# Laying out the embedding attention's score operands through HBM, one iteration ahead

**Profiler page.** The page is one execution under the profiler, slowest core; times in us unless marked ns, Lnnn a source line. Parts: engine busy times, 40 slices in busy tenths (PEclk is TensorE's granted clock), DMA queues, the critical chain, the costliest instruction groups (busy, mean ns, idle before and its releaser), DMA issues.

```text
span 1682.2 us, 33066 instructions
## 1 busy us (share of the span) xinstructions
PE 1470.0 (87%) x10193; PEld 1145.5 (68%) x10193; DVE 856.4 (51%) x2276; ACT 742.1 (44%) x1484; POOL 368.5 (22%) x1184
## 2 busy tenths in 40 slices
PE   4689898989898989898989999998989693999898
PEld 3467676768686767676777777777777472566565
DVE  3254656565656565656665656565656352121121
ACT  3445454555545454545454545464636240211211
POOL 3111122222222222222213132222222211011011
PEclk9799999999999999999999999999999875999999
DMA  5200000000000000000000000000000202222420
GB/s 148 78 1 8 7 14 6 13 6 11 6 7 6 8 6 8 6 8 6 8 6 14 0 14 0 14 0 14 0 14 0 61 2 87 71 75 70 141 73 1
DMA packets 39952, 42.83 MB, mean 25 GB/s; under 512 B 13781, under 2 KB 34769, under 8 KB 39920
## 3 DMA queue, kind: packets, MB, share of 16 engines
q1 hardware_dynamic: 34176, 30.69, 6.1%
q0 software_dynamic: 5744, 11.73, 2.6%
HBM read 30.95 MB, written 16.91 MB: 28 GB/s over the span
## 4 chain that ended last, share of the span: by engine, by line
PE 55%; issue 13%; DVE 11%; POOL 10%; DMA 4%; ACT 3%; POOLq 2%; SPq 1%; DVEq 0%; ACTq 0%
PE bank L1220 7%; PE bank L1005 7%; PE bank L1264 7%; PE bank L1120 7%; PE bank L1073 4%; PE bank L1088 4%; PE bank L1045 4%; PE bank L1024 3%; DMA scaled<-in_L_ffn_b_dram 3%; PE bank L1063 2%; DVE stats L735 2%; PE bank L998 2%; POOL corr L456 2%; POOL corr L455 2%; POOL corr L454 2%
## 5 line engine op out<-in xcount | busy, mean ns | idle before, releaser
L759 DVE TENSOR_REDUCE blockmax<-bank 128x2 f32<-128x512 f32 (+1 forms) x512 | 313.7, 622 | 221.9 <-PE bank L1045 118.5
L580 ACT ACTIVATE prob<-bank 128x512 f32<-128x512 f32 (+1 forms) x512 | 273.9, 542 | 302.3 <-PE bank L1073 150.5
L1045 PE MATMUL bank<-KS_tok,QS_tok 128*128 128x256 f32 x512 | 130.4, 345 | 55.1 <-DVE blockmax L759 54.4
L1045 PE MATMUL bank<-KS_att,QS_att 128*128 128x128 f32 (+1 forms) x512 | 145.6, 346 | 4.1 <-DVE blockmax L759 4.1
L1045 PEld LDWEIGHTS bank<-KS_tok,QS_tok 128*128 128x128 f32 x512 | 85.2, 205 | 88.6 <-DVE blockmax L759 70.3
L695 ACT ACTIVATE hid<-bank,mb_sb 128x512 f32<-128x512 f32 x64 | 44.0, 687 | 206.1 <-PE bank L1252 206.1
L1220 PE MATMUL bank<-feats,w_sb 128*128 128x256 f32 x512 | 127.9, 393 | 1.1 <-ACT feats L678 1.1
L572 ACT ACTIVATE negmaxT<-bank 4x256 fp32r<-4x256 f32 (+1 forms) x128 | 53.0, 414 | 169.5 <-PE bank L1053 169.5
L1024 PE MATMUL bank<-identr,xq_parts 128*128 128x128 f32 x800 | 105.4, 257 | 21.5 <-ACT xq_parts L619 11.5
L1066 PE MATMUL bank<-negmaxT,identr 128*128 128x512 f32 x256 | 121.3, 474 | 2.7 <-ACT negmaxT L572 0.4
L1120 PE MATMUL bank<-w_sb,hid 128*128 128x256 f32 x512 | 121.5, 381 | 1.0 <-issue 1.0
(11 more groups left out here) (198 smaller groups left out, 2749.1 us busy)
## 6 DMA issues: line engine op xcount, KB each, us to landing
w_sb<-in_L_ffn_W_dram SPq DMA_DIRECT2D x8, 1024.0 KB, 6.9
expert_slots<-h1b POOLq DMA_DIRECT2D x1, 4160.0 KB
xe<-expert_slots SPq DMA_DIRECT2D x8, 520.0 KB, 3.7
out_dram<-h2row SPq DMA_DIRECT2D x16, 256.0 KB, 2.2
feats<-in_L_ffn_W_dram SPq DMA_DIRECT2D x4, 1024.0 KB, 5.9
mw<-in_L_ffn_W_dram SPq DMA_DIRECT2D x4, 1024.0 KB, 8.7
w_sb<-in_L_tok_w_dram SPq DMA_DIRECT2D x2, 1024.0 KB, 10.7
scaled<-in_L_ffn_b_dram SPq DMA_DIRECT2D x8, 128.0 KB, 7.4
```

The lines of the kernel that those rows point to most:

```text
L580: act.activation(prob[:, g % 2, r, a:], bank[2 + h % 2][:, a:], ACT.Exp, scale=SCALE).then_inc(probs, 1)
L759: dve.tensor_reduce(dst, src, AX_X, ALU.max).then_inc(maxed, 1)
L1045: ins = pe.matmul(tile[:, col:col + keys], QS[s][:, h // 2, t * P:(t + 1) * P], KS[s][:, h // 2, h % 2, 0:keys], start=True, stop=not causal)
```

**Timings so far.**

| | before |
|---|---|
| time, median of 3 | 1680.88 us (1677.37 to 1681.17) |
| the profiled execution | 1683.98 us, span 1682.2 us |
| TensorE (PE) busy | 1470.0 us, 87% |
| VectorE (DVE) busy | 856.4 us, 51% |
| ScalarE (ACT) busy | 742.1 us, 44% |
| GpSimd (POOL) busy | 368.5 us, 22% |
| granted TensorE clock, mean share of full | 0.949 |
| moved by DMA | 42.83 MB, 25 GB/s |

**Computes.**

```python
x = emb[V]                                    # (16, 256, 256)
qh = x.reshape(B, S, num_heads, hd)           # 16 heads of 16
scores = jnp.einsum('bqhd,bkhd->bhqk', qh, qh) / jnp.sqrt(jnp.float32(hd))
attn = jax.nn.softmax(scores, axis=-1)
ctx = jnp.einsum('bhqk,bkhd->bqhd', attn, qh).reshape(B, S, D)
x1 = _layernorm(x + ctx @ w_o, gamma1, beta1)
h = _layernorm(x1 + (jax.nn.relu(x1 @ w1 + b1) @ w2 + b2), gamma2, beta2)
...
h = h + causal_attention(_layernorm(h))
h = h + routed_ffn(_layernorm(h))
```

**Modification.** The tile xq_parts is gone for the embedding attention (a four-place q_parts stays for the causal one). GpSimd copies the gathered rows of the next sequence into xp with the features reordered (parity of the head, feature in the head, pair of heads). TensorE turns that tile once, four matmuls into bank 7 in slot 36. ScalarE copies the bank, rounded, to high_x, and VectorE writes the rest to low_x; these use the tiles of normed_h2 and normed_h1. SyncE stores both in a scratch in HBM (two transfers), then loads them from there into QS and KS of the embedding attention (16 transfers in two halves of the heads), once the scores of the current sequence are done. The masked halves of KS are cleared once at the start. TensorE waits for the half that a head needs. ScalarE's normalisations that write normed_h1 and normed_h2 wait for the stores.

```diff
-TOK_BANK, TOK_LEFT = [7, 6, 7, 7, 7, 7, 7, 6], [0, 0, 1, 3, 4, 5, 6, 2]
...
-TOK_TURN_SLOT = [36, 38, 39, 44, 46, 48, 49, 51]
...
+    split_dram = nc.dram_tensor("split_x", [2, 2, HD, NB, S], F32).ap()
...
-        xq_parts = sb("xq_parts", [P, T, NB, 5, 2 * HD], F32R)
+        q_parts = sb("q_parts", [P, T, NB, 4, 2 * HD], F32R)
...
-        KS = {s: sb(f"KS_{s}", [P, NB, 2, S], F32R) for s in ("tok", "att")}
+        KS = dict(tok=sb("KS_tok", [P, 2, NB, S], F32R), att=sb("KS_att", [P, NB, 2, S], F32R))
...
+        xp, high_x, low_x = scaled, normed_h2[:].bitcast(F32R), normed_h1[:].bitcast(F32R)
...
+        PARTED = 2 * DMA
+        STACKED = 8 * DMA
...
+            def part(i):
+                for level, (tile, ready) in enumerate(((high_x, high_ready), (low_x, low_ready))):
+                    after_apart(sp, ready, count(i, 0, 1, 1))
+                    sp.dma_start(split_dram[level].rearrange("r d b q -> (d b) r q"), tile[:].bitcast(F32)
+                                 ).then_inc(x_parted, DMA)
+
+            def stack():
+                for half in range(2):
+                    b0, b1 = half * NB // 2, (half + 1) * NB // 2
+                    for r in range(2):
+                        for level in range(2):
+                            places = slice(r * 64 + level * 32, r * 64 + level * 32 + 32)
+                            src = split_dram[level, r, :, b0:b1, :].rearrange("d (a b) q -> d a (b q)", a=1)
+                            sp.dma_start(QS["tok"][places, b0:b1, :].rearrange("p b q -> p (b q)").bitcast(F32),
+                                         src.to_broadcast([HD, 2, (b1 - b0) * S])).then_inc(x_stacked[half], DMA)
+                    for r in range(2):
+                        for level in range(2):
+                            places = slice(r * 64 + level * 32, r * 64 + level * 32 + 32)
+                            src = split_dram[:, r, :, b0:b1, :].rearrange("l d b q -> d l (b q)")
+                            sp.dma_start(KS["tok"][places, r, b0:b1, :].rearrange("p b q -> p (b q)").bitcast(F32), src
+                                         ).then_inc(x_stacked[half], DMA)
+
+            part(0)
+            sp.wait_ge(x_parted, PARTED)
+            sp.wait_ge(keys_cleared, 1)
+            stack()
 
...
+                if on[0]:
+                    part(i + 1)
+                    after_apart(sp, x_parted, count(i, 0, PARTED, 2 * PARTED))
+                    after_apart(sp, scores, run_count("tok", i, H, H))
+                    stack()
...
+            def order(i):
+                after_apart(pool, gathered, count(i, 0, T * DMA, T * DMA))
+                after_apart(pool, x_turned, count(i, 0, 1, 0))
+                for t in range(T):
+                    ins = pool.tensor_copy(xp[:, t].rearrange("p (r d j) -> p r d j", r=2, d=HD),
+                                           xg[:, t].rearrange("p (j r d) -> p r d j", r=2, d=HD))
+                ins.then_inc(x_ordered, 1)
+
...
+            pool.memset(KS["tok"][:].bitcast(F32), 0.0).then_inc(keys_cleared, 1)
+            order(0)
...
-                    after_apart(pool, x_split, count(i, 0, 1, 1))
+                    after_apart(pool, x_ordered, count(i, 0, 1, 1))
...
+                if tok:
+                    order(i + 1)
...
-            act.wait_ge(x_split, 1)
-            repeat(xq_parts, ((1, 4), (2, 3), (1, 0)), x_parts)
-            for m in range(0, 2 * G, 2):
-                stack("tok", 0, m, TOK_BANK[m])
+            act.wait_ge(vec_const, N_FIRST)
+            def split_x(i):
+                after(act, x_turned, count(i, 0, 1, 1))
+                after(act, x_parted, count(i, 0, PARTED, 0))
+                leave(high_x[:], 7).then_inc(high_ready, 1)
+
+            split_x(0)
...
+                        after(act, x_parted, count(i, 0, PARTED, PARTED))
...
-                    if n == 35 and tok:
-                        after(act, x_split, count(i, 0, 1, 2))
-                        repeat(xq_parts, ((1, 4), (2, 3), (1, 0)), x_parts)
+                    if n == 36 and tok:
+                        split_x(i + 1)
...
-                    if n in TOK_TURN_SLOT and tok:
-                        m = TOK_TURN_SLOT.index(n)
-                        if m % 2 == 0:
-                            stack("tok", i + 1, m, TOK_BANK[m])
...
             def split(dst, src, who):
-                a = 1 if dst is xq_parts else 0
+                a, b = (0, 2) if dst is q_parts else (0, 1)
                 flat, src = dst[:].rearrange("p t b l w -> p (t b) l w"), src[:].rearrange("p t (b w) -> p (t b) w", b=NB)
                 link(dve.tensor_copy(flat[:, :, a, :], src))
-                dve.tensor_tensor(flat[:, :, a + 1, :], src, flat[:, :, a, :].bitcast(F32),
+                dve.tensor_tensor(flat[:, :, b, :], src, flat[:, :, a, :].bitcast(F32),
                                   ALU.subtract).then_inc(who, 1)
+
+            def split_x(i):
+                after(dve, high_ready, count(i, 0, 1, 1))
+                after(dve, x_parted, count(i, 0, PARTED, 0))
+                dve.tensor_tensor(low_x[:], bank[7].rearrange("p (c q) -> p c q", c=C2), high_x[:].bitcast(F32),
+                                  ALU.subtract).then_inc(low_ready, 1)
 
...
-                    if n == 34 and tok:
-                        after(dve, gathered, count(i, 0, T * DMA, 2 * T * DMA))
-                        if att:
-                            after(dve, turned["att"], count(i, 1, 2 * G, 2 * G))
-                        split(xq_parts, xg, x_split)
...
+                    if n == 37 and tok:
+                        split_x(i + 1)
...
+            def operands_ready(s, i, h):
+                if s == "tok":
+                    after(pe, x_stacked[h // 8], count(i, 0, STACKED, STACKED))
+                    return
+                for turn_of in (2 * (h // 4), 2 * (h // 4) + 1):
+                    turn_left(pe, s, i - 1 if s == "att" else i, 0, turn_of)
...
-            pe.wait_ge(x_parts, 1)
-            for m in range(2 * G):
-                turn_parts("tok", 0, m, TOK_BANK[m], TOK_LEFT[m])
+            pe.wait_ge(vec_const, N_FIRST)
+            pe.wait_ge(x_ordered, 1)
...
-                    if n in TOK_TURN_SLOT and tok:
-                        m = TOK_TURN_SLOT.index(n)
-                        if m == 0:
-                            after(pe, x_parts, count(i, 0, 1, 2))
-                        if m == 3 and routed:
+                    if n == 36 and tok:
+                        after(pe, x_ordered, count(i, 0, 1, 2))
+                        turn(7, xp, x_turned)
+                    if n == SLOTS - 1:
+                        if tok:
+                            after(pe, low_ready, count(i, 0, 1, 2))
+                        if routed:
                             after(pe, ranks_read, count(i, 2, 1, 1))
-                        if m == 7:
-                            after(pe, relu_act, count(i, 0, 2, 2))
-                        turn_parts("tok", i + 1, m, TOK_BANK[m], TOK_LEFT[m])
                     if n == 42 and tok:
...
```

More of the change, by code:

```diff
@@ L56 @@
 ATT_BANK, ATT_LEFT = [7, 5, 6, 7, 5, 6, 7, 5], [0, 0, 0, 1, 2, 3, 4, 5]
-TOK_BANK, TOK_LEFT = [7, 6, 7, 7, 7, 7, 7, 6], [0, 0, 1, 3, 4, 5, 6, 2]
 ATT_TURN_SLOT = [22, 23, 24, 25, 26, 27, 28, 29]
-TOK_TURN_SLOT = [36, 38, 39, 44, 46, 48, 49, 51]
 DOWN_SLOT = [0, 2, 4, 5]
 UP = [(43, 6), (45, 5), (47, 6), (49, 5)]
-STEADY_VECTOR = 41
+STEADY_VECTOR = 40
 STEADY_POOL = 55
@@ L209, in lm_tower_kernel @@
         pool_late = sem("pool_late")
+        keys_cleared = sem("keys_cleared")
         vec_const = sem("vec_const")
@@ L230, in lm_tower_kernel @@
         ctx_normed = {s: sem(f"ctx_normed_{s}") for s in ("tok", "att")}
-        turned = {s: sem(f"turned_{s}") for s in ("tok", "att")}
-        stacked = {s: (sem(f"stacked_k_{s}"), sem(f"stacked_q_{s}")) for s in ("tok", "att")}
+        turned = dict(att=sem("turned_att"))
+        stacked = dict(att=(sem("stacked_k_att"), sem("stacked_q_att")))
+        x_stacked = [sem("x_stacked0"), sem("x_stacked1")]
+        x_ordered, x_turned, x_parted = sem("x_ordered"), sem("x_turned"), sem("x_parted")
+        high_ready, low_ready = sem("high_ready"), sem("low_ready")
         values_ready = {s: sem(f"values_ready_{s}") for s in ("tok", "att")}
         gathered = sem("gathered")
-        x_split, x_parts = sem("x_split"), sem("x_parts")
         ctxnT_turned = sem("ctxnT_turned")
@@ L321, in run_count, with ring_count, probs_count @@
             return i * (2 * per) + ((-1 if s == "tok" else 0) * per + c)
+        def ring_count(s, i, per, c):
+            return run_count(s, i, per, c)
+        def probs_count(s, i, c):
+            return run_count(s, i, H, c)
         def first_run(i, per, c):
@@ L345, in experts @@
                 body(E // 2 - 1, k, k == 0)
+        N_FIRST, N_CONST = 8, 10
         block = ctx.enter_context(nc.Block())
@@ L497, in iteration @@
                                    ).then_inc(scattered, DMA)
```

(91 more changed lines are left out.)

**Estimate beforehand.** TensorE was taken to bound the steady loop. Per iteration, net 3.6 us of turns and a 0.70 us copy, less about 1 us, were put at 3.2 us, 51 over 16; 1681 - 51 + 5 = 1635 us, range 1608 to 1666.

**After the run.** Run time stayed within half a per cent, down by 0.36%.

| | before | after |
|---|---|---|
| time, median of 20 runs each | 1679.8 us (1675.2 to 1684.5) | 1673.5 us (1666.9 to 1680.8) |
| ratio after / before | | 0.9964, 95% interval 0.9952 to 0.9975 |
| span of the profiled execution | 1682.2 us | 1673.7 us |

What follows compares the result with a forecast made beforehand.

Steps and rivals of the forecast that it cites:

- 3.2 us for each of 16 iterations: Balance of the removed and added TensorE work, the removed copy and the longer wait: 51 us saved over 16 iterations.
- TensorE sets the time in the steady loop, so work taken from its queue is nearly worth its own time.: Steady loop: TensorE waits for little, so its removed work counts nearly fully; ScalarE's and VectorE's only through waits it ends.
- TensorE's 5.0 us of waiting for row maxima: Steady loop, over two iterations (160 us): TensorE waits 5.0 us for VectorE's row maxima.
- The eight turns cost 4.2 us, 0.53 us each.: Embedding parts, each iteration: removing eight turns, 32 small matmuls, saves 4.2 us of TensorE; one added turn leaves net 3.6 us.
- a copy of 0.70 us: One copy of turned parts, in the chain of waits with 0.70 us, goes too.
- Three removed turns filled a wait, which grows by about 1 us.: Ahead of the feed-forward turn: three removed turns filled the wait for its normalisation, which grows by about 1 us.
- The transfers stay hidden; if they do not, about 1715 us.: Store and loads: about 12 us for the first half, hidden; otherwise scores wait some 5 us each iteration; slower given 0.09.
- The start costs perhaps 5 us more.: Before the first scores: ordering, turn, split, store and load in series are not hidden, perhaps 5 us more.

**Why the prediction was wrong.**

The prediction was 1635 us, 46 us less, by 3.2 us for each of 16 iterations; the steady iterations gave 0.42 us each. **The main cause is in two halves: the removed turns were worth 1.6 us an iteration in TensorE's queue and not 3.2 us, and 1.2 us of that was given back because the lengthened idle time ahead of the feed-forward turn (TensorE's four transposes of the normalised features) let TensorE's clock fall to half in 10 of 14 iterations, at 1.55 us for most of the falls.** With twelve dummy matmuls put into that idle time the falls there vanished, and the changed kernel took 1661.0 instead of 1673.5 us.

- *"TensorE sets the time in the steady loop, so work taken from its queue is nearly worth its own time."* Wrong for at least a third of the loop. Of 82.6 us, 28.4 us (the down-projection to the normalised input h1 of the causal attention, 19.2 us, of which the first 2 us are still TensorE's, and the attention's output to the feed-forward turn, 9.1 us) end with a chain of small dependent operations on VectorE and GpSimd, and a further 15.0 us do so in part. The two stretches did not shrink in the changed kernel. With two instead of three Newton steps for each inverse deviation on GpSimd, and TensorE's work untouched, the kernel before took 1615.6 instead of 1678.8 us, and these two stretches gave 3.0 and 0.55 us an iteration, the 15.0 us 0.5 us. This is how such a chain looks in the chain of waits, here after the change (start, length, engine and line):

```profile
585.25 0.20 POOL corr L506
585.63 0.20 POOL corr L507
586.01 0.20 POOL corr L508
586.39 0.20 POOL rstd_y L509
```

A step takes 0.20 us and the next starts 0.38 us after it; twelve such steps and two more stand in each normalisation. The prediction took TensorE's 5.0 us of waiting for row maxima as the price of the maxima. In part they were late because VectorE, which takes its instructions in order, stood waiting for a normalisation, 1.9 us behind the down-projection: with the shorter chains it waited 0.4 us there, and TensorE's wait for the maxima fell from 54.2 to 29.8 us over 1160 us.

- *"The eight turns cost 4.2 us, 0.53 us each."* The term was mis-sized: that is busy time, and it holds the tail in which the next matmul already runs. In the timeline of the kernel before (start, length, then the matmul) a full turn holds the queue for 0.34 us, though it is 0.51 us long:

```profile
648.02 0.51 PE L1024 MATMUL bank<-identr,xq_parts 128*128 128x128 f32 x4
648.36 0.41 PE L1063 MATMUL bank<-negmaxT,identr 128*128 128x384 f32 x1
```

The Trainium skill ("Perfetto Trace Analysis", section "Identifying the Most-Contended Engine") says of the busy share of matmuls that it is not a good measure of how close a kernel is to its roofline, because the instructions are pipelined. The rows above show such pipelining on one group: 0.51 us long, 0.34 us to the next start. The stretch behind the feed-forward turn, which lost five of the turns, fell by 1.56 us where the clock stayed up (25.93 to 24.37 us); the prediction's terms make 3.35 us of it, five times 0.53 us and a copy of 0.70 us. The copy was mis-sized too: it stood in the chain of waits with 0.70 us, but TensorE did other work meanwhile and idled only 0.16 us an iteration for it. Two of the five turns stood partly in time spent waiting for ScalarE: ahead of one wait for its exponentials TensorE idled 0.26 us before and 0.58 us after the change. With three quarters of the same five turns cut in the kernel before, only 0.80 us was gained. (The prediction's own terms, 3.6 and 0.7 less 1.0, add up to 3.3 us and not 3.2 us, which moves its sum by 2 us.)

- *"Three removed turns filled a wait, which grows by about 1 us."* Right in direction, and their removal was worth nothing, as forecast: from the attention's output to the feed-forward turn it stayed at 9.13 us and TensorE's wait in it grew from 0.95 us to 1.63 us. What was missed is what the idle time does to the work behind it. In the changed kernel the granted clock goes from 1.00 to 0.50 one microsecond behind the turn and stays there for most of the next 4 us, while the score and up-projection matmuls run. Cutting nine matmuls from the same place in the kernel before, with no new transfer, made it slower, 1694.0 instead of 1681.4 us, with 4 falls in 14 iterations; filling the idle time of the changed kernel took them all away. The Trainium skill ("TensorE: Matmul & The Clock Gate", section "What's actually happening") has the clock gated by how busy the array has been, with only two states, half and full; the trace agrees, 0.50 and 1.00 in whole stretches.

- *"The transfers stay hidden; if they do not, about 1715 us."* Right. The last load was issued by 643.7 us for scores at 655.7 us, and with the loads left out the kernel took 1674.6 us, as with them. The traffic does not bring the falls either: without the loads there were as many, and they came in the kernel before with the DMA engines idle.

- *"The start costs perhaps 5 us more."* About right. The first attention's output was added at 57.4, 57.6, 57.6 and 59.7 us in four profiles with the old start, and at 60.0, 61.7 and 62.0 us in three with the new one: 3 us more. The first scores came 2 us later, at 28.1 instead of 26.1 us; the rest goes with a fall of the clock between 55 and 62 us, which one of the four and two of the three had. The first iteration then gave 3 us back.

So of 3.2 us an iteration, half was never there, and three quarters of the other half went to the clock.

**What to carry to other kernels.**

Price a matmul by the start-to-start time of its neighbours in the timeline, not by its busy time, and only in stretches where nothing else holds the queue. Cut an iteration at the same instructions in all its rounds: a stretch that does not move when work leaves it is held by a chain, and an engine's wait for another may be that engine's own wait for a third. Before taking filler out of a wait of TensorE, look at the granted clock behind it; a kernel that idles a little longer can run the following matmuls at half speed, and useless matmuls can then pay for themselves.

**What the runs showed of the hardware that was not expected.**

Waits of TensorE ahead of the feed-forward turn of 0.4 to 0.96 us were followed by no fall of the clock (four profiles), 1.5 us by 4 falls in 14 iterations (one profile), and 1.63 us by 10 in 14 (two profiles); the step between them is narrow, and the same wait brings a fall in some iterations only.

In the stretch that the chains hold, a fall of the clock cost nothing. The kernel before has falls too, 5.1 us at half clock an iteration, most of it between the down-projection and the normalised h1, which TensorE turns at 605.7 us:

```profile
603.00:604.00 1.00, 1.00 (x13) 0.39 (x8) 0.00 (x0) 0.00 (x0) 0.47 (x3) 0.50 0.00 0
604.00:605.00 1.00, 0.65 (x8) 0.00 (x0) 0.00 (x0) 0.45 (x1) 0.73 (x3) 0.50 0.00 0
```

With nine matmuls cut from the kernel before, the stretch from the down-projection to h1 took 19.24 us both where the clock stayed up in it and where it stood at half for 5.6 us.

Where the fall behind the feed-forward turn was prevented, slow stretches behind the next normalisation became more frequent (8 in 14 instead of 2, at 1.2 us): where falls are prevented in one place, they can come in another. What selects the iterations was not settled. Loading 2 MB into SBUF per iteration, 41 instead of 14 GB/s over the steady loop, left the stretches without a fall the same to 0.1 us.
